# An attention block whose next context is turned by VectorE and transfers instead of TensorE

### What is the reference?

```python
def _L0_xattn_ref(q, k, v, Wq, bq, Wk, bk, Wv, bv, Wo, bo):     # q = layernorm(x); k = v = ctx_1024
    qh = _split_heads(q @ Wq.T + bq)                            # 16 heads of 32
    kh = _split_heads(k @ Wk.T + bk)
    vh = _split_heads(v @ Wv.T + bv)
    scores = jnp.einsum('bhqd,bhkd->bhqk', qh, kh) / jnp.sqrt(HEAD_DIM)
    scores = jnp.where(causal[None, None], scores, -jnp.inf)
    attn = jax.nn.softmax(scores, axis=-1)
    out = jnp.einsum('bhqk,bhkd->bhqd', attn, vh)
    return out.transpose(0, 2, 1, 3).reshape(B, S, D) @ Wo.T + bo

x = x + _L0_xattn_ref(_layernorm(x), ctx_1024, ctx_1024, ...)   # x, ctx: (8, 512, 512) float32
x = x + _L0_ffn_ref(_layernorm(x), ...)                         # rank-128 factors, 2048 wide, gelu
```

### What does the change do?

The context of the next batch is no longer transposed by TensorE. After the minima of slot (g=1, u=2), VectorE transposes the four token tiles of 512 columns in 32x32 blocks into `halfway[0]`; 16 transfers (8 by SyncE, 8 by GpSimd) exchange the blocks back into the buffer of the context; in slots (2, 1) and (2, 2) ScalarE and VectorE split the tiles from SBUF into `cxT`, two tiles in each. `made_in` loses its "c" entries; one value product moves to the next batch's g = 0, one key product to g = 2, two of the four "x" turns to g = 1, and the normalising of those tiles earlier. The feed-forward phase is untouched.

```diff
+        context_in = [vc[:, i, :, :].rearrange(...).rearrange("p (i t k c) -> p i t k c", i=Q, t=NT, k=NK) for i in range(2)]
...
+        CTX_BY_POOL = 8
+        CTX_TURNED_IN = 1
+        CTX_SPLIT_IN = {(2, 1): (0, 1), (2, 2): (2, 3)}
...
             if g == 0:
-                return [("q", 2), ("k", 2), ("q", 3), ("k", 3)]
+                return [("v", 3), ("q", 2), ("k", 2), ("q", 3)] + ([("k", 3)] if kind == "last" else [])
             if g == 1:
                 if kind == "first":
-                    return [("q", 2), ("k", 2), ("bo", 0), ("q", 3), ("k", 3)] + keys("c")
+                    return [("q", 2), ("bo", 0), ("q", 3), ("x", 0), ("k", 2), ("x", 1)]
...
-                return [("c", 0), ("o", 0), ("c", 1), ("o", 1), ("c", 2), ("o", 2), ("c", 3), ("o", 3)]
+                return [("o", 0), ("o", 1), ("x", 0), ("o", 2), ("x", 1), ("o", 3)]
...
             if g == 2:
-                return [("v", 0), ("x", 0), ("v", 1), ("x", 1), ("v", 2), ("x", 2), ("k", 0), ("x", 3)]
-            return [("q", 0), ("v", 3), ("q", 1), ("k", 1)]
+                return [("x", 2), ("x", 3), ("k", 3), ("q", 0), ("q", 1), ("v", 0)]
+            return [("k", 0), ("v", 1), ("v", 2), ("k", 1)]
...
-        NORMALISED_IN = {(1, 1): (0,), (1, 2): (1, 2), (2, 0): (3,)}
+        NORMALISED_IN = {(1, 0): (0, 1), (1, 1): (2,), (1, 2): (3,)}
...
+        def context_arrived(half, i, j):
+            return context_in[half][j * (P // Q):(j + 1) * (P // Q), i, :, :, :].rearrange("p t k c -> p (t k c)")
...
 # SyncE, GpSimd: g == 1, behind exchange(grp, 1)
+            def exchange_context(b, half):
+                sp.wait_ge(ctx_blocked, (b + 1) * NT)
+                for i, j in PAIRS[:-CTX_BY_POOL]:
+                    sp.dma_start(context_arrived(half, i, j), turned_block(0, i, j)).then_inc(ctx_exchanged, 16)
...
 # GpSimd: the step's rstds(b + 1) from g == 1, ahead of exchange(grp, 0), to g == 0, behind exchange(grp, 1)
...
 # ScalarE: in slots of CTX_SPLIT_IN, behind exps(2, 3)
+            def context_hi(b, half, t):
+                act.wait_ge(ctx_exchanged, (b + 1) * 16 * (len(PAIRS) - CTX_BY_POOL))
+                act.wait_ge(ctx_exchanged_pool, (b + 1) * 16 * CTX_BY_POOL)
+                nc.scalar.activation(cxT[:, 0, :, t * P:(t + 1) * P].rearrange("p k (i c) -> p k i c", i=Q),
+                                     context_in[half][:, :, t, :, :].rearrange("p i k c -> p k i c"), ACT.Copy).then_inc(ctx_rounded, 1)
...
 # VectorE: the same slots, behind turn_blocks
+            def context_lo(b, half, t):
+                cols = slice(t * P, (t + 1) * P)
+                dve.wait_ge(ctx_rounded, b * NT + t + 1)
+                nc.vector.tensor_tensor(cxT[:, 1, :, cols].rearrange("p k (i c) -> p k i c", i=Q),
+                                        context_in[half][:, :, t, :, :].rearrange("p i k c -> p k i c"),
+                                        cxT[:, 0, :, cols].bitcast(FP32).rearrange("p k (i c) -> p k i c", i=Q), ALU.subtract).then_inc(ctx_split, 1)
+            def turn_context(b, grp, half):
+                dve.wait_ge(ctx_loaded, b * 16 + 32)
+                dve.wait_ge(exchanged[0], (grp + 1) * 16 * (len(PAIRS) - BY_POOL[0]))
+                dve.wait_ge(exchanged_pool[0], (grp + 1) * 16 * BY_POOL[0])
+                for t in range(NT):
+                    nc.vector.transpose(halfway[0][:, :, t, :, :].rearrange("p j k c -> p k j c"),
+                                        vc[:, half, t, :].rearrange("p (k j c) -> p k j c", j=Q, c=P // Q)).then_inc(ctx_blocked, 1)
...
             def turn_blocks(b, kind, g, u):
...
+                if u == 0 and g == CTX_TURNED_IN + 1 and kind != "last":
+                    dve.wait_ge(ctx_exchanged, (b + 1) * 16 * (len(PAIRS) - CTX_BY_POOL))
+                    dve.wait_ge(ctx_exchanged_pool, (b + 1) * 16 * CTX_BY_POOL)
...
 # TensorE: ahead of the first value product, and of the first key product
+                    if kind != "ahead" and key in (("v", 0), ("k", 0)):
+                        pe.wait_ge(ctx_split, b * NT + (1 if key[0] == "v" else NT))
```

More of the change, by code:

```diff
@@ L111, in attention_phase @@
         turned = [sb(f"turned{u}", [P, Q, HG, NT - u, P // Q]) for u in range(2)]
+        context_in = [vc[:, i, :, :].rearrange("p t d -> p (t d)").rearrange("p (i t k c) -> p i t k c", i=Q, t=NT, k=NK) for i in range(2)]
         turned_last = turned[0][:, :, :, :, :].rearrange("p i h k c -> p (i h k c)").rearrange("p (j n) -> p j n", j=HG)
@@ L178, in attention_phase @@
         exchanged_pool = [sem(f"exchanged_pool{u}") for u in range(2)]
+        ctx_blocked = sem("ctx_blocked")
+        ctx_exchanged = sem("ctx_exchanged")
+        ctx_exchanged_pool = sem("ctx_exchanged_pool")
+        ctx_rounded = sem("ctx_rounded")
+        ctx_split = sem("ctx_split")
         weighed = sem("weighed")
@@ L456, in step @@
                     exchange(grp, 1)
+                    if g == CTX_TURNED_IN and kind != "last":
+                        exchange_context(b, 1 - odd)
                     if g == 0 and kind == "last":
@@ L523, in exchange, with exchange_context @@
                     pool.dma_start(arrived(u, i, j), turned_block(u, i, j)).then_inc(exchanged_pool[u], 16)
+            def exchange_context(b, half):
+                pool.wait_ge(ctx_blocked, (b + 1) * NT)
+                for i, j in PAIRS[-CTX_BY_POOL:]:
+                    pool.dma_start(context_arrived(half, i, j), turned_block(0, i, j)).then_inc(ctx_exchanged_pool, 16)
             rstds(0)
             def step(b, kind, odd=None):
+                odd = b % 2 if odd is None else odd
                 for g in range(NG):
@@ L532, in step @@
                         spread_rden(grp)
-                    if g == 1 and kind != "last":
-                        rstds(b + 1)
                     exchange(grp, 0)
@@ L538, in step @@
                     exchange(grp, 1)
+                    if g == 0 and kind != "last":
+                        rstds(b + 1)
+                    if g == CTX_TURNED_IN and kind != "last":
+                        exchange_context(b, 1 - odd)
                     if begun and g == 1:
@@ L568, in value @@
                 act.wait_ge(*is_ready(b, kind, (name, t)))
+                if (name, t) == ("v", 0):
+                    act.wait_ge(ctx_split, (b + 1) * NT)
                 nc.scalar.activation(vc[:, half, t, :], bank(kind, (name, t))[:, :], ACT.Copy).then_inc(leaves(kind, (name, t)), 1)
@@ L643, in empty @@
                         elif name in "vV":
-                            value(b, kind, name, n, odd if name == "V" else 1 - odd)
+                            value(b, kind, name, n, odd if name == "V" or n == NT - 1 else 1 - odd)
                         if half == 0 and (name, n) == spreads_after(kind, g, u):
@@ L656, in step @@
                     exps(b, kind, slot, (2, 3))
+                    if kind != "last" and (g, u) in CTX_SPLIT_IN:
+                        for t in CTX_SPLIT_IN[g, u]:
+                            context_hi(b, 1 - odd, t)
                     empty(g, u, 1)
@@ L710, in turned_out, with turn_blocks @@
                 nc.vector.tensor_copy(turned_last[:, j, :], bank(kind, ("t", slot, j))[:, :]).then_inc(leaves(kind, ("t", slot, j)), 1)
-            def turn_blocks(b, g, u):
+            def turn_blocks(b, kind, g, u):
                 grp = b * NG + g
@@ L796, in step @@
                     if u < 2:
-                        turn_blocks(b, g, u)
+                        turn_blocks(b, kind, g, u)
+                    if u == 2 and g == CTX_TURNED_IN and kind != "last":
+                        turn_context(b, grp, 1 - odd)
+                    if kind != "last" and (g, u) in CTX_SPLIT_IN:
+                        for t in CTX_SPLIT_IN[g, u]:
+                            context_lo(b, 1 - odd, t)
                     empty(g, u, 1)
@@ L880, in product @@
                         wait_left(b, kind, keys("x"), key)
-                    if key == ("k" if kind == "ahead" else "v", 0):
+                    if kind == "ahead" and key == ("k", 0):
                         wait_left(b, kind, keys("c"), key)
+                    if kind != "ahead" and key in (("v", 0), ("k", 0)):
+                        pe.wait_ge(ctx_split, b * NT + (1 if key[0] == "v" else NT))
                     if key == ("bo", 0):
```

### What does the profiler show before the change?

The page is one execution under the profiler, slowest core; times in us unless marked ns, Lnnn a source line. Parts: engine busy times, 40 slices in busy tenths (PEclk is TensorE's granted clock), DMA queues, the critical chain, the costliest instruction groups (busy, mean ns, idle before and its releaser), DMA issues. The chain is left out here.

```text
span 973.5 us, 20498 instructions
## 1 busy us (share of the span) xinstructions
PE 910.6 (94%) x7205; PEld 694.7 (71%) x7205; DVE 689.3 (71%) x1880; ACT 642.2 (66%) x1683; POOL 374.5 (38%) x680
## 2 busy tenths in 40 slices
PE   5999999998999999999899999997798999999998
PEld 5777776776776777677677767775576777787776
DVE  5667677878768777777886787777847766677654
ACT  5567766666765777676677666765546776776765
POOL 1234544466445556445655455654501001110000
PEclk9999999999999999999999999998999999999999
DMA  8233584485466469457646844784853555674544
GB/s 292 73 101 78 145 214 120 121 205 141 132 161 167 131 149 227 126 120 168 163 128 146 209 120 129 159 235 129 175 175 85 158 106 135 120 173 106 107 97 124
DMA packets 86826, 142.43 MB, mean 146 GB/s; under 512 B 22466, under 2 KB 31170, under 8 KB 86596
## 3 DMA queue, kind: packets, MB, share of 16 engines
q1 hardware_dynamic: 60868, 92.86, 34.1%
q0 software_dynamic: 25856, 48.27, 23.1%
HBM read 65.55 MB, written 16.78 MB: 85 GB/s over the span
## 5 line engine op out<-in xcount | busy, mean ns | idle before, releaser
L523 POOL DMA_DIRECT2D turned<-halfway x544 | 268.1, 503 | 100.3 <-DVE halfway L720 82.4
L729 DVE CUSTOM_DVE_ANT_0 score_ps<-score_ps,causal_add 128x128 f32<-128x128 f32 (+3 forms) x512 | 232.4, 521 | 55.1 <-PE score_ps L981 54.3
L591 ACT ACTIVATE probs_wide<-score_ps,shift 128x512 f32<-128x512 f32 (+1 forms) x256 | 160.4, 646 | 77.7 <-DVE shift L729 77.7
L591 ACT ACTIVATE probs_last<-score_ps,shift 128x256 f32<-128x256 f32 (+1 forms) x256 | 104.5, 430 | 55.4 <-DVE shift L729 55.4
L720 DVE STREAM_TRANSPOSE halfway<-probs_wide 128x512 f32<-128x512 f32 (+1 forms) x256 | 140.1, 604 | 0.2 <-ACT probs_wide L591 0.2
L1282 DVE TENSOR_TENSOR hT<-gelu,hT 128x512 fp32r<-128x512 f32 x128 | 88.0, 690 | 69.9 <-ACT hT L1269 69.8
L1262 ACT ACTIVATE gelu<-psf,b1c 128x512 f32<-128x512 f32 x128 | 88.3, 690 | 48.8 <-PE psf L1403 45.1
L981 PE MATMUL score_ps<-k,q 32*128 32x512 f32 (+3 forms) x1024 | 96.6, 469 | 25.5 <-ACT probs_wide L591 18.0
L1412 PE MATMUL psf<-hT,wkT 128*128 128x512 f32 x384 | 108.6, 399 | 2.3 <-DVE hT L1282 1.8
L1403 PE MATMUL psf<-pT,wqT 128*128 128x512 f32 x384 | 109.4, 401 | 0.0
L892 PE MATMUL ring<-xnT,wqT 128*128 128x512 f32 x384 | 104.0, 407 | 0.0
(11 more groups left out here) (127 smaller groups left out, 1474.3 us busy)
## 6 DMA issues: line engine op xcount, KB each, us to landing
turned<-halfway POOLq DMA_DIRECT2D x288, 64.0 KB, 2.4
turned<-halfway SPq DMA_DIRECT2D x224, 64.0 KB, 2.7
turned<-halfway SPq DMA_DIRECT2D x256, 48.0 KB, 2.4
turned<-halfway POOLq DMA_DIRECT2D x256, 48.0 KB, 2.1
xbuf<-in_x_dram SPq DMA_DIRECT2D x8, 1024.0 KB, 6.4
vc<-in_ctx_dram SPq DMA_DIRECT2D x8, 1024.0 KB, 8.3
xres<-x_scratch SPq DMA_DIRECT2D x8, 1024.0 KB, 8.7
xres<-in_x_dram POOLq DMA_DIRECT2D x8, 1024.0 KB, 12.2
```

The costliest lines, as they stand in the source:

```text
L523: pool.dma_start(arrived(u, i, j), turned_block(u, i, j)).then_inc(exchanged_pool[u], 16)
L591: done = nc.scalar.activation(probs[u][:, h, c0:c1], score_ps[:, h, c0:c1], ACT.Exp, scale=-1.0, bias=shift[:, par, h, i:i + 1], accum_out ...
L729: done = nc.vector.tensor_tensor_reduce(out=score_ps[:, h, c0:c1], in0=score_ps[:, h, c0:c1], in1=causal_add[:, S - (c1 - c0):S], scale=1. ...
```

### What were the times without the change?

| | us |
|---|---|
| median of 3 runs (lowest, highest) | 974.07 (973.41, 974.23) |
| the profiled execution's own time | 975.31 |
| its span | 973.5 |
| PE busy | 910.6 (94%) |
| DVE busy | 689.3 (71%) |
| ACT busy | 642.2 (66%) |
| POOL busy | 374.5 (38%) |
| exchange transfer of 64 KB issued by POOL, issue to landing | 2.4 |
| exchange transfer of 64 KB issued by SP, issue to landing | 2.7 |
| chain that ended last: PE, DVE, ACT, issue | 20%, 3%, 2%, 2% of the span |

### What did the forecast say?

The prediction took TensorE to bound the attention phase. From 974.1 us it subtracted 11.5 for removed context turns and added 3 given back, forecasting 965.6 us, with a range of 960.5 to 974.0.

### What happened to the run time?

Change in run time: +1.4%.

| | before | after |
|---|---|---|
| median, us (runs) | 973.74 (4) | 987.46 (4), 984.04 to 991.47 |
| the profiled execution's own time | 975.31 | 988.43 |
| its span | 973.5 | 986.6 |
| PE busy | 910.6 | 903.5 |
| DVE busy | 689.3 | 712.9 |

The ratio is 1.0143, with a 95% interval from 1.0114 to 1.0173: the kernel became slower by 1.4%. TensorE lost 7.1 us of busy time, as it should, and the span grew by 13.1 us. In the changed kernel L1049 makes the scores, L788 their minima, L629 the exponentials, L779 turns the probabilities, L761 turns the context, L612 and L752 split it, L746 splits x, and L1056 turns the last probabilities on TensorE.

A forecast was written before the change was run, and what follows sets the result against it.

The forecast's parts named there:

- 28 turns of a tile at 0.41 us: Attention phase, TensorE: four context turns of a tile in each of seven batches leave its queue, saving 11.5 us.
- About a fifth of the removed turns: TensorE slots ending in a wait for exponentials: there the wait grows instead, part of 3 us given back.
- the 3 us given back: Allowance for grown waits for exponentials and for two context splits behind VectorE's transposes in slot (2, 1), together 3 us.
- The splits of the context are as many as before: VectorE, slot (2, 1): same count, two slots later, two splits behind its transposes; cost within the shared 3 us.
- The exchange ends near 169.5: Context buffer: transposes end near 163, eight issues near 167, last transfer 169.5; next write 170.7, so no stall.
- The strongest way to the other side: Late exchange holds VectorE at slot (2, 0); minima, exponentials, scores slip 2 to 2.5 us per batch: 978 us (slower: 0.14).

### Why was the prediction wrong?

**The outcome, 987.5 instead of 973.7 us, has one main cause: splits of the turned context (the remainders of its tiles 0 and 1) stand in VectorE's queue ahead of the minima of slot (2, 2).** There they hold up minima, exponentials and the scores of slot (3, 0) in turn, and TensorE stood still for 1.9 us in each batch, in four of seven batches followed by a slot longer by 1.5 us (about three us at a granted clock of 0.50). A slot (g, u) is unit u of query tiles of head group g; 12 make a batch. With only those remainders moved behind the minima, the kernel took 972.5 us, ratio to before 0.9984 (0.9962 to 1.0005), and slot (2, 2) 7.55 instead of 8.97 us. That is 14.9 us less than 987.5.

**TensorE sets the pace, and 28 turns of a tile at 0.41 us are 11.5 us.** The removed work is real: TensorE's busy time fell by 7.1 us in the changed kernel, where the stretches at half clock lengthen it, and by 11.6 us with the splits moved, where they are gone. The gain was even larger at first. Slots (1, 0) to (1, 2), group 1, became 3.0 us shorter per batch, 21 us in seven, because the new order of output products also took a wait of 1.16 us for the residual's tile away and cut waits for exponentials. That was not forecast.

**About a fifth of the removed turns lay in slots that end in a wait for the exponentials, and there the wait grows.** It was one of four turns, in slot (1, 0), and that slot became 0.49 us shorter, with a wait of 0.20 instead of 0.63 us. This part of the 3 us given back was not needed there; the waits that grew were in group 2, for the reasons below.

**The splits of the context are as many as before, only two slots later, and cost no more than part of 3 us.** This is the step that failed. The count was right and the place was not priced. In slot (2, 1) VectorE had no idle time between its transposes and the next minima even before the change, and minima of the next slot are the next thing that everything waits for. The pair took 2.35 us there instead of 1.29, with one of the two beside GpSimd's subtraction for attnT (1.55 us) in each of seven batches; behind the minima each took 0.68 to 0.69 us again. The prediction named this slot as nearly continuous and gave 3 us for the whole kernel, the waits for exponentials included; slot (2, 2) alone grew by 1.5 us per batch, 10.6 in seven, and the stretches at 0.50 took about 6 more in the profiled execution (four times 1.5). How many batches have such a stretch changes: with a buffer of its own for the turned context, two of seven had one behind the same wait.

The Trainium skill, page GPSIMD Engine Reference, section Specifications, says that GpSimd shares its SBUF interfaces with VectorE and contends with VectorE instructions that have two SBUF inputs. The trace agrees: the new split reads both inputs from SBUF and took up to 1,791 ns beside GpSimd, while splits of x tiles, which read one input from PSUM, took 1.29 us for two beside the same operation, and no such split took over 692 ns in the kernel before.

**The exchange ends near 169.5 and the next write of the buffer starts at 170.7, so there is no stall.** The end was right, 169.2, by luck, since group 1 had become shorter by then, and the stall came all the same: 1.18 us in the batch that the forecast was read from, 0.32 to 1.18 us in batches 1 to 6. Counted from the scores of slot (1, 2), VectorE was ready for the next write 15.2 us later, not 14.2 as in the kernel before, but the exchange ended 16.4 us after them in that batch instead of the 13.0 of the forecast. Two terms of that sum were too small. The transposes ended 8.7 us after the scores instead of 6.5, behind later minima and an output and an x tile that stood ahead of them. And the issues were priced by GpSimd's 3.9 us while SyncE needed 6.05 for its eight in this batch, 4.96 at the least; eight issues of SyncE had taken 4.96 us in the trace before too. With a buffer of its own for the turned context the kernel took 980.8 us, 6.7 less than 987.5.

**A cost that was not named: the bank wait.** Two turned x tiles side by side in slot (2, 0) hold two of three PSUM banks until VectorE splits them, and TensorE waited 1.36 us per batch for one. With one of them moved one place down the list the kernel took 998.6 us, and with one moved to group 1 996.9 us. The traces show the first of these, and the second together with the other two edits: slot (2, 0) fell from 7.98 to 7.07 us, and another slot gained a longer or an about equal wait. The price of the wait is seen in the trace and was not taken away by any run.

**The strongest way to the other side, 978 us.** It named a chain that the trace does show, transposes, minima, exponentials and scores held up one after another, but the exchange as its only source. Slots (2, 0) to (2, 2) grew from three: about 1.4 us per batch with the bank wait, 0.9 with the exchange and 1.5 with the splits, before the clock. That also says why the work taken from TensorE brought so little even with the splits behind the minima: group 1 was 3.0 us shorter per batch, but slot (2, 0) 1.4 and slot (2, 1) 0.8 us longer, and the batch 81.7 instead of 82.5 us.

Whether the own buffer and the splits behind the minima together, with the x tiles left where the change put them, end below the kernel before was not tried. An estimate, if the two gains of 14.9 and 6.7 us add up, is 965.9 us.

### What carries over to other kernels?

When work moves from the engine that bounds to one that runs at 70%, price the place in its queue and not its share: list what stands next behind it, and how many engines wait for that in turn. Put work that nobody waits for behind the operation that feeds the loop, not ahead of it; here that order alone was worth 15 us of 987. And count both ends of a small margin from the same event, with the issues priced on the slower of the engines that make them: here a margin of 1.2 us met an exchange that took up to 3.4 us longer than its forecast.

### What did the runs show of the hardware?

- A subtraction on VectorE of 128x512 with both inputs in SBUF took 0.69 us alone (median) and up to 1.79 us beside a subtraction on GpSimd, which took 1.55 us there. Two with one input in PSUM took 1.29 us together beside the same operation.
- Block transposes of 128x512 took the same time for probabilities (0.67 us on average, 2.49 us for four in a row) and for the context (0.68 us, 2.48 us for four).
- Eight transfers of 64 KB were issued in 3.9 us by GpSimd in each of seven batches and in 4.96 to 6.05 us by SyncE.
- Behind the same idle time of TensorE, 1.9 us, slot (3, 0) took 8.1 us in four of seven batches, each with about three us at a granted clock of 0.50, and 6.6 us in the other three, with the clock at 1.00.
